# A four-layer graph network on eight cores: when graph two's adjacency rows are masked and loaded, and when graph one's row sums are ended

### Which function is being tuned?

```python
# layer 0 (layer 2 is the same without abs)
norm = ((jnp.sum(jnp.abs(adj), -1) + 1e-06) ** (-0.5))[..., None]
f_hom = (adj @ ((x @ theta) * norm)) * norm
gate = sigmoid(x @ W_t + b_t)
x = layernorm(x + elu(gate * f_hom + (1.0 - gate) * (x @ W_h)))
# layer 1: three products with adj / (row sum + EPS), then leaky relu
curr = x @ W.T;  out = conv_w[0] * curr
for k in range(1, 4):
    curr = adj_norm @ curr;  out = out + conv_w[k] * curr
# layer 3
x = layernorm(x + adj @ (x @ weight) + bias)
```

### What was edited?

Four edits. The masks and sums of graph two's row tiles 0 and 1 stand at output tiles 0 and 1 of step 0's product instead of 1 and 3. In layer 0 `end_sums` stands behind the first pair's `shares` instead of behind all four pairs. On SyncE the loads of graph two's row tiles from 2 on wait until graph one's transposed tile 5 has landed. Nothing is computed differently.

```diff
-ROWS_AHEAD = 2
+ROWS_AHEAD, ROWS_BEHIND = 2, 5
@@ LOOKS, second graph
-         {(0, True, 1): [0], (0, True, 3): [1], (0, True, 5): [2], (0, True, 7): [3], (1, False, 0): [4],
+         {(0, True, 0): [0], (0, True, 1): [1], (0, True, 5): [2], (0, True, 7): [3], (1, False, 0): [4],
@@ SyncE
+            def first_there(m):
+                sp.wait_ge(*adj_there(0, m))
+                sp.sem_inc(waits_apart, 1)
+
             for n, (s, m) in enumerate(PASSED):
                 if n >= STAGES:
                     stage_free(*PASSED[n - STAGES])
@@
                     load_half_x(1, 0)
                     load_half_x(1, 1)
                     sp.dma_start(second_weight, second).then_inc(load_second, 16)
+                    first_there(ROWS_BEHIND)
@@ ScalarE, end of a step's part before the products
                     for u in range(PAIRS - 1 if step.layer else 0, PAIRS):
                         shares(step, u)
-                if step.layer == 0:
-                    end_sums(step)
+                        if step.layer == 0 and u == 0:
+                            end_sums(step)
```

### What did one profiled run look like?

One profiled execution on the slowest core, in us unless ns is written; L12 is line 12 of the kernel. 1 busy time (PEld: TensorE's weight loads), 2 busy tenths in 40 slices (PEclk: granted clock), 3 DMA queues, 4 the chain that ended last, 5 costly groups with the idle time before them and its releaser, 6 DMA issues.

```text
span 306.1 us, 5166 instructions; the slowest of 8 cores (305.0 to 306.1 us)
## 1 busy us (share of the span) xinstructions
PE 287.0 (94%) x1736; PEld 254.9 (83%) x1736; DVE 223.9 (73%) x507; ACT 192.5 (63%) x424; POOL 120.3 (39%) x213
## 2 busy tenths in 40 slices
PE   2699999899989999999999999999999999999990
PEld 2588997789988888889888888889998998888990
DVE  0789399968996879497796648674888479983483
ACT  2689959895789574358654434685569862733431
POOL 0054616628621200246120034663223515876753
PEclk9999999999999999999999999999999999999997
DMA  6999999992000000000000000000000000000043
GB/s 166 301 323 344 322 333 311 298 322 83 0 3 0 2 0 0 2 0 2 2 0 0 0 2 1 0 2 1 2 0 2 1 0 3 0 0 2 13 162 107
DMA packets 6845, 23.84 MB, mean 78 GB/s; under 512 B 672, under 2 KB 1056, under 8 KB 6560
## 3 DMA queue, kind: packets, MB, share of 16 engines
q1 hardware_dynamic: 4608, 15.08, 15.7%
q0 software_dynamic: 2208, 8.39, 9.0%
HBM read 21.37 MB, written 2.10 MB: 77 GB/s over the span
## 4 chain that ended last, share of the span: by engine, by line
PE 73%; DVE 9%; ACT 7%; DMA 4%; issue 3%; SPq 1%; POOL 1%; ACTq 0%; DVEq 0%; POOLq 0%
PE product_ps L586 29%; PE product_ps L591 12%; PE product_ps L642 9%; PE x_ps L519 9%; DMA stage_adj<-in_adj_rows 4%; PE product_ps L519 3%; PE product_ps L533 3%; PE logit_ps L533 3%; PE turn_ps L476 2%; ACT f_parts L772 2%; PE x_ps L678 1%; DVE mixed L1207 1%; ACT f_parts L906 1%; DVE abs_adj L1042 1%; PE turn_ps L678 1%
## 5 line engine op out<-in xcount | busy, mean ns | idle before, releaser
L586 PE MATMUL product_ps<-f_parts,adj 128*128 128x512 f32 x384 | 89.8, 392 | 0.0
L586 PEld LDWEIGHTS product_ps<-f_parts,adj 128*128 128x128 f32 x384 | 71.3, 188 | 14.6 <-DVE f_parts L1147 0.2
L591 PE MATMUL product_ps<-f_parts,adj 128*128 128x256 f32 x512 | 66.0, 285 | 1.1 <-DMA adj<-in_adj_t 1.0
L591 PEld LDWEIGHTS product_ps<-f_parts,adj 128*128 128x128 f32 x512 | 62.6, 191 | 2.0 <-issue 1.4
L845 ACT ACTIVATE x<-y,shift,rstd 128x256 f32<-128x256 f32 x62 | 33.9, 597 | 33.2 <-POOL shift L1405 33.2
L1399 POOL TENSOR_SCALAR rstd<-mean_var 128x2 f32<-128x2 f32 x31 | 7.5, 242 | 78.5 <-DVE mean_var L1260 73.4
L642 PE MATMUL product_ps<-adj,f_parts 128*128 128x512 f32 (+1 forms) x160 | 30.5, 348 | 0.2 <-DVE f_parts L1087 0.2
L642 PEld LDWEIGHTS product_ps<-adj,f_parts 128*128 128x128 f32 x160 | 25.6, 190 | 4.2 <-DVE f_parts L1087 0.6
L857 ACT ACTIVATE gate<-product_ps,norms 128x256 f32<-128x256 f32 x32 | 14.7, 471 | 20.1 <-PE product_ps L586 19.8
L519 PE MATMUL x_ps<-w_hi,xt_hi 128*128 128x512 f32 (+1 forms) x64 | 24.7, 386 | 2.6 <-DVE w_lo L1266 2.4
L1403 POOL TENSOR_TENSOR rstd<-rstd,minus_half 128x2 f32<-128x2 f32 x31 | 24.5, 789 | 2.6
(11 more groups left out here) (152 smaller groups left out, 633.6 us busy)
## 6 DMA issues: line engine op xcount, KB each, us to landing
stage_adj<-in_adj_rows SPq DMA_DIRECT2D x16, 512.0 KB, 10.7
adj<-in_adj_t POOLq DMA_DIRECT2D x8, 512.0 KB, 15.3
adj<-in_adj_t POOLq DMA_DIRECT2D x1, 2560.0 KB, 17.8
x<-in_x SPq DMA_DIRECT2D x4, 512.0 KB, 12.2
adj<-in_adj_t POOLq DMA_DIRECT2D x1, 1536.0 KB, 12.5
stage_adj<-in_late SPq DMA_DIRECT2D x1, 1024.0 KB, 9.4
out<-x SPq DMA_DIRECT2D x1, 1024.0 KB, 3.9
out<-x SPq DMA_DIRECT2D x3, 256.0 KB, 3.0
```

The source lines that it names most:

```text
L586: last = nc.tensor.matmul(whole_bank(step, stage, t), block, f, start=m == 0, stop=m == T - 1)
L591: last = nc.tensor.matmul(product_bank(step, stage, t), block, f, start=(m == 0 and part is f_hi), stop=(m == T - 1 and part is f_lo))
```

### How fast was the old version?

| | before |
|---|---|
| median of 3 runs | 309.49 us (308.52 to 339.56) |
| profiled execution | 307.94 us |
| span of its slowest core | 306.1 us |
| PE busy | 287.0 us (94%) |
| DVE / ACT / POOL busy | 223.9 / 192.5 / 120.3 us |
| DMA share of the core's queues from 20 to 70 us | 1.04 to 1.06 |
| granted clock of PE, 0 to 100 us | 1.00 |

### Did it help?

Change in run time: +1.0%.

| | before | after |
|---|---|---|
| median | 308.45 us of 8 runs | 311.84 us of 8 runs |
| ratio of after to before | | 1.0103, 95% interval 1.0081 to 1.0126 |
| span of the slowest core, profiled execution | 306.1 us | 311.1 us |
| spans of the eight cores | 305.0 to 306.1 us | 305.7 to 311.1 us |
| TensorE busy, slowest core | 287.0 us | 288.5 us |

The change costs 1.0%, where 0.7 us off was forecast. One run in each row of medians, at about 340 us, had a slowed die; the ratio leaves such runs out. The eight cores, which stood within 1.1 us of each other, now stand 5.4 us apart.

The account below looks back on a forecast made before the run. From 33 to 54 us DMA is saturated and VectorE dense from 36.9; TensorE bounds the rest, with 1.97 us of stalls at most recoverable. VectorE's 0.7 us gain passes through: 309.1 to 308.4 us, range 307.0 to 309.7.

Parts of the forecast that it names:

- 0.7 us off: VectorE takes row tile 2's mask at 45.6 instead of 46.35 us, and all of the gain passes to the end.
- the right wait and the right tile: SyncE's new wait issues graph two's row tile 2 only when tile 5 is there, limiting VectorE's gain to 0.7, not 2.2.
- first failing step: Loads on SyncE: tile 5 there at about 41 us, row tile 2 landing at about 45.5, 0.8 us later than before.
- second failing step: Behind step 1's start: TensorE is busy nearly without a gap, so all of the 0.7 us should pass to the end.
- The other side: Row tile 2 lands at 47.5, VectorE and ScalarE stand, step 1 starts 1.2 us later: 310.3 us; slower over 2%: 0.01.
- 309.1 us: The forecast's starting time for the kernel before, taken between the two lower runs.
- The gain from the early masks: Both masks fall into VectorE's idle time; its dense stretch could run about 2.2 us earlier, covering TensorE's 1.01 us stall.
- Tiles 6 and 7 come earlier: Graph one's transposed tiles: TensorE's 0.96 us of stalls go, but that time is spent again in the wait for VectorE.

Follow-up runs that it names:

- the looks moved: Full change with its wait on tile 5, masks and sums of graph two's row tiles 2 and 3 moved to step 1's row tile 0: 309.67 us, ratio 1.0043.

### Why was the prediction wrong?

**The main cause.** The change makes SyncE hold back graph two's row tile 2 until graph one's transposed tile 5 has landed, at 40.6 to 42.8 us. By then SyncE's earlier loads are through (the last lands at 41.1 to 42.8) and GpSimd's queue nearly so; the tile takes 3.9 to 7.5 us from its issue and is there at 45.0 to 49.9 us by core instead of 44.1 to 45.6. VectorE and ScalarE stand in front of it in the middle of the product of layer 0, the last read of that product comes late, and TensorE stalls 1.7 to 5.2 us in one piece before it can go on with graph two. Behind that stall its granted clock falls to about 0.50 on seven of the eight cores, which costs another 1.3 to 2.5 us. The wait alone, put into the old kernel, gave a ratio of 1.0076 (1.0056 to 1.0095); the change with only the wait removed gave 0.9994 (0.998 to 1.0008).

**Late, but by how much.** The prediction named the right wait and the right tile. Its first failing step is the size of one term: it estimated that transposed tile 5 is there at about 41 us, took 4.5 us from issue to landing, for which it had no row, and put the row tile at 45.5 us, 0.8 us late. On the core that ended last tile 5 was there 1.3 us later, at 42.3, and the row tile took 7.5 us and came at 49.9. The trace of before had a warning: the median from issue to landing of such a 512 KB row load is 10.7 us, and the shortest of all 16 was 7.5, though these stood behind other loads. The Trainium skill, in "DMA: Bandwidth & Descriptors", section "Anatomy of one DMA", fits about 2.0 us plus the bytes over 436 GB/s for one DMA on GpSimd's path, by which an estimate for 512 KB is 3.2 us; this load went by SyncE's path, with others issued right behind it, and no core of this trace came down to 3.2 us.

**The clock.** The second failing step is a term that the prediction put at nothing without a reason: it let TensorE run on at full speed behind its stall. On the core from which it had worked its sum out, core 5, the tile came at 46.2 us, 0.7 later than forecast, and step 1's second tile started at 54.16, 0.2 us earlier than before instead of 0.7. Had the clock held, that core would have lost nothing. But the granted clock was 0.53 at 56 to 58 us, the stretch to step 1's product took 14.97 us instead of 13.49, and the span grew from 306.1 to 307.2. On the slowest core, core 4, TensorE stood 5.18 us, and from 58 to 60 us its granted clock was 0.50 (1.2 GHz), then 0.77; the same stretch took 14.77 us, 1.28 more behind a start that was 3.56 us late. Together they are 4.84 of the 5.0 us by which the slowest span grew. That it is the clock is shown by the run with the wait alone: two cores with the same stall of 1.81 us and the same start within 0.04 us took 13.52 us at a clock of 1.00 and 15.04 us at 0.89, with the same matmuls and no stall in between. The idle time of before was of a similar size on core 5, 1.97 us, but in three pieces, and the clock stayed at 1.00; the change made one piece of 2.39 us of it.

**The eight cores.** The prediction worked the sum out on one core. The time is that of the slowest of eight, and a landing that scatters by 4.9 us between cores (45.0 to 49.9) counts at its latest. Core 3, where the tile came at 45.0 and the clock held, spans 305.7 us, within the 305.0 to 306.1 of before; the same program on core 4 spans 311.1.

**The other side.** The prediction's case for slower was this very one, tile 2 landing 2 us later still, at 47.5, and it priced it at 310.3 us. Five of the eight cores came within half a microsecond of that landing or later (47.1 to 49.9). Core 2, at 47.39, started step 1's second tile 1.7 us later than it had before (55.40 and 53.68), not far from the 1.2 us that the prediction gave this case, but its product 3.15 us later, the rest being the clock. So the lateness was named and given far too little room in the range, which ended at 309.7, and its price lacked the clock. The prediction also started from 309.1 us, where the eight runs of before have a median of 308.45; that is no part of the miss, since it forecast a small gain and 1.0% was lost.

**The gain from the early masks.** That both masks and the earlier row sums would fit into VectorE's idle time held: the first mask moved from 36.9 to 33.3 us. That this was worth time did not. With the masks and sums alone the ratio was 0.9994, no difference that can be measured. In the old kernel TensorE waited for VectorE's last read on only three of the eight cores (1.01, 0.37 and 0.32 us), while it waited for graph one's transposed tiles on all of them. Without the new wait, the stalls for VectorE were gone and those for the tiles stayed (0.26 and 1.03 us for tiles 6 and 7 on its slowest core). The first two masks also took 1.73 and 1.91 us in their new place, not 1.13 and 1.22.

**"Tiles 6 and 7 come earlier."** That held: they landed at 43.7 and 44.9 us on the slowest core, and TensorE waits for neither there, though 0.75 us for tile 5. As foretold, the time went into the wait for VectorE.

**When the wait ends, and where the tile is read.** With the same wait on tile 3, released at 35.3 to 36.6 us while SyncE's earlier loads were still moving, DMA kept moving 309 to 359 GB/s from 40 to 46 us (core 0), the clock stayed at 1.00 and the ratio was 0.9979 (0.996 to 0.9997). With the wait on tile 5 kept but the reads of row tiles 2 and 3 moved behind the product, the ratio was 1.0043 (1.0016 to 1.0069) instead of 1.0103, again without a fall of the clock.

**Open.** Why the load took between 3.9 and 7.5 us with the queues nearly run out, and why the cores differ, is not settled: on the slowest one DMA was busy at 44 to 48 us but moved only 170 to 227 GB/s, with the next row tiles in flight beside it. It is not always the same core: in the seven runs that the ratio counts core 4 was the slowest three times, and cores 0, 1, 2 and 6 once each. Whether the load was slow to land because the queues had run out, or was only issued too late, no run tells apart. Nor does a run show why, after the same stall of 1.81 us, the clock fell on one core and not on another. The full change and the wait alone, 1.0103 and 1.0076, have intervals that overlap, so whether the early masks add to the loss is open too.

### What carries over to other kernels?

Before holding a load back to give another priority, find out what is left in the queues when the hold ends; release it while earlier work is still moving, and price a restart by the slowest landing that the trace shows. Price the stall with the clock behind it: idle time gathered into one piece can cost more than its length. Ask who reads the held data and what stands behind that reader in its order: here a mask that could stand later blocked the reads that TensorE waited for. On several cores, read the stall that a change is to remove on every one; if the slowest core is set by another wait, removing it gives nothing.

### What did the runs show of the hardware that was not expected?

- From issue to landing, a 512 KB load with nearly nothing ahead of it and others right behind it took 3.9 to 7.5 us on eight cores that ran the same program.
- After the change, TensorE's granted clock stayed at 1.00 behind a stall of 1.66 us (core 3) and fell behind stalls of 2.39 to 5.18 us (the other seven), to 0.50 to 0.55 in the lowest stretch of 2 us. With the wait alone, stalls of 1.80 and 1.81 us on cores 5 and 3 left it at 1.00, and stalls of 1.81 and 1.88 us on cores 7 and 1 were followed by 0.50 at 56 to 58 us. With the looks moved, it stayed at 1.00 behind a stall of 2.05 us.
- Some 13.5 us of matmuls at full clock took 14.8 to 16.2 us where the clock had fallen.
- VectorE's mask of 128x1024 integers took 1.73 us (row tile 0) and 1.91 us (row tile 1) while GpSimd ran its elementwise gates. It was 1.22 us for row tile 1 when the gates were done, but 1.13 us for row tile 0 before the change, though gates ran beside it then too (36.14 to 39.15 us), so the gates alone don't explain the slower one.
